# A sequential scan of Newton-Schulz steps: working on rows instead of turned columns, with the 512-wide momentum update behind the gram operation on VectorE

### What does this kernel compute?

```python
def _newton_schulz(G):
    a, b, c = (3.4445, -4.775, 2.0315)
    X = G.T / (jnp.linalg.norm(G) + 1e-07)
    A = X @ X.T
    Bm = b * A + c * (A @ A)
    return (a * X + Bm @ X).T

def step(carry, inp):
    S, m = carry
    xi, ki, qi, di = inp
    eps = di / (1.0 + di * jnp.sum(ki * ki, axis=-1, keepdims=True))
    err = jnp.einsum('bdn,bn->bd', S, ki) - xi
    grad = (eps * err)[..., None] * ki[:, None, :]
    m = BETA * m + grad
    S = S - ALPHA * jax.vmap(_newton_schulz)(m)
    y = jnp.einsum('bdn,bn->bd', S, qi)
    return ((S, m), y)
```

### Which lines change?

The momentum is kept turned only (`outer` and `m_b`, in turns), with the state pairs on partitions. The error stays in rows; VectorE multiplies it by a row of gains (`g_row`), and four matmuls over 32 rows each (`block_ones`) spread it over the partitions into four banks. VectorE reads these 512 columns twice: once for the products with the old momentum (`u_col`), and once for the new momentum, and the second of these two stands behind the operation that forms `gram`. The transposes, the copy of the turned momentum, the two matmuls that brought the error back to the inner rows and GpSimd's gradient go away. Products of k with the momentum (`mg_rows`) and, every second step, the rows of gains and inputs (`pair_rows`) are new on TensorE. The norm and its powers move to ScalarE and GpSimd. The loads of the gate half of the input projection and of the output projection come in permuted order; the round trip of the scaled keys through DRAM goes away.

```diff
@@ TensorE @@
-            e_bank, a_bank, mg_bank, sp_bank = bank[0], bank[1], bank[2], bank[4]
-            g2_bank, st_bank, mt_bank = bank[5], bank[6], bank[7]
+            e_bank, up_bank, y1_bank, st_bank = bank[4], bank[5], bank[6], bank[7]
+            eps_bank = bank[0][:, P:2 * P]
             flat_p = p_bd[:, :, :].rearrange("p n b -> p (n b)")
+            def next_rows(par, n):
+                return now_all[par][:, 0:n] if par == 0 else now_all[par][:, B:B + n]
+            def pair_rows():
+                for c in range(C):
+                    mm(eps_bank[32 * c:32 * c + ROWS, :], eps_in[:, c, :], ident[:, :], start=True, stop=True)
+                for c in range(C):
+                    last = mm(e_bank[32 * c:32 * c + ROWS, 0:P], x_in_rows[:, c, :], ident[:, :], start=True, stop=False,
+                              skip_group_check=True)
+                last.then_inc(pair_done, 1)
             def base_terms(kq_t):
                 for c in range(C):
-                    last = mm(e_bank[32 * c:32 * c + kq_t.shape[1], 0:P], kq_t, s_b[:, c, :], start=True, stop=False,
+                    last = mm(e_bank[32 * c:32 * c + ROWS, 0:P], kq_t, s_b[:, c, :], start=False, stop=False,
                               skip_group_check=True)
                 last.then_inc(base_ready, 1)
-            def minus_x(t):
-                mm(a_bank[:, 0:C * B], neg_ident[:, :], x_a[:, bass.ds(t, 1)].rearrange("p o c b -> p (o c b)"),
-                   start=True, stop=False, skip_group_check=True)
-            def to_inner():
-                mm(a_bank[:, 0:2 * C * B], e_c[:, :], pick[:, :], start=False, stop=True,
-                   skip_group_check=True).then_inc(a_ready, 1)
-            def s_update(cs):
+            def mg_rows(k_t, m_old, half):
+                for c in range(C):
+                    mm(e_bank[32 * c:32 * c + 2 * B, P + half * P:2 * P + half * P], k_t, m_old[:, c, :], start=False, stop=False,
+                       skip_group_check=True)
+            def s_update(m_old, cs):
                 for c in cs:
-                    last = mm(st_bank[:, c * P:(c + 1) * P], flat_p, m_b[:, c, :], start=False, stop=False,
+                    last = mm(st_bank[:, c * P:(c + 1) * P], flat_p, m_old[:, c, :], start=False, stop=False,
                               skip_group_check=True)
                 return last
...
-            base_terms(kq[:, 0, :])
-            with pe.Fori(0, L // 2) as i:
-                for par in range(2):
-                    t = i * 2 + par
-                    pe.wait_ge(mb_ready, LEAD + t)
+            mm(e_bank[:, :], flat_p, zeros, start=True, stop=True, skip_group_check=True)
+            pe.wait_ge(pair_ready, 1)
+            pair_rows()
+            base_terms(first_kq[:, :])
+            with pe.Fori(0, L // PAIR) as i:
+                for par in range(PAIR):
+                    t = i * PAIR + par
+                    m_old = m_t[1 - par]
                     pe.wait_ge(wbd_ready, LEAD + t)
                     for c in range(C):
-                        last = mm(e_bank[32 * c:32 * c + B, 0:P], w_bd[:, :], m_b[:, c, :], start=False, stop=True,
-                                  skip_group_check=True)
+                        last = mm(e_bank[32 * c:32 * c + 2 * B, 0:P], w_bd[par][:, :], m_old[:, c, :], start=False,
+                                  stop=True, skip_group_check=True)
                     last.then_inc(err_ready, 1)
-                    pe.wait_ge(y_saved, LEAD + t)
-                    minus_x(t)
-                    pe.wait_ge(e_copied, t + 1)
-                    to_inner()
+                    pe.wait_ge(g_ready, t + 1)
+                    for c in range(C):
+                        last = mm(bank[c][:, 0:P], block_ones[32 * c:32 * c + ROWS, :], g_row[32 * c:32 * c + ROWS, :],
+                                  start=True, stop=True)
+                    last.then_inc(gs_ready, 1)
+                    pe.wait_ge(mg_ready, t + 1)
+                    pe.wait_ge(gsq_ready, t + 1)
+                    mm(y1_bank[:, 0:2], block_ones[:, :], mg_gg, start=True, stop=True).then_inc(gg_ready, 1)
                     pe.wait_ge(pbd_ready, LEAD + t)
                     pe.wait_ge(sb_ready, LEAD + t)
-                    s_update((0,))
-                    pe.wait_ge(g_ready, t + 1)
-                    for c in range(C):
-                        last = mm(mg_bank[32 * c:32 * c + B, 0:P + B], m_g[:, c, N, :],
-                                  m_g[:, c, :, :].rearrange("p n b -> p (n b)"), start=True, stop=True,
-                                  skip_group_check=True)
-                    last.then_inc(mg_ready, 1)
-                    s_update((1, 2))
-                    pe.wait_ge(ur_ready, t + 1)
-                    mm(sp_bank[:, 0:N + 1], spread_u[:, :], u_row[:, :], start=True, stop=True).then_inc(spread_ready, 1)
-                    s_update((3,)).then_inc(s_ready, 1)
-                    def turn_m(c):
-                        return nc.tensor.transpose(mt_bank[:, c * P:(c + 1) * P], m_a[c], ident[:, :])
-                    pe.wait_ge(ma0_ready, LEAD + t + 1)
-                    turn_m(0)
-                    pe.wait_ge(ma_ready, t + 1)
-                    for c in range(1, C - 1):
-                        turn_m(c)
+                    s_update(m_old, (0, 1, 2))
+                    pe.wait_ge(eye_ready, t + 1)
+                    mm(up_bank[:, 0:N], block_ones[:, :], u_eye[:, :], start=True, stop=True).then_inc(ur_ready, 1)
+                    s_update(m_old, (3,)).then_inc(s_ready, 1)
+                    pe.wait_ge(trace_ready, t + 1)
+                    pe.wait_ge(kbd_ready, t + 1)
+                    pe.wait_ge(gram_ready, t + 1)
+                    mm(y1_bank[:, N:2 * N], k_bd[:, :, :].rearrange("p n b -> p (n b)"), gram[:, :],
+                       start=True, stop=True).then_inc(y1_ready, 1)
+                    pe.wait_ge(mb_ready, t + 1)
+                    if par == 1:
+                        pe.wait_ge(pair_ready, i + 2)
+                        pe.wait_ge(yt_ready, i + 1)
+                        pair_rows()
+                    pe.wait_ge(sb_ready, LEAD + t + 1)
+                    base_terms(next_rows(par, ROWS))
+                    mg_rows(next_rows(par, 2 * B), m_t[par], 1 - par)
                     pe.wait_ge(bd_ready, t + 1)
-                    mm(g2_bank[:, 0:N], gram_bd[:, :, :].rearrange("p n b -> p (n b)"), gram[:, :],
+                    mm(up_bank[:, 2 * N:3 * N], gram_bd[:, :, :].rearrange("p n b -> p (n b)"), gram[:, :],
                        start=True, stop=True).then_inc(gram2_ready, 1)
-                    turn_m(C - 1).then_inc(mt_ready, 1)
-                    pe.wait_ge(sb_ready, LEAD + t + 1)
-                    pe.wait_ge(now_ready, t + 1)
-                    base_terms(now[par][:, F_KQ.start:F_KQ.start + 32])
...
@@ VectorE @@
...
+            def invert(half, t):
+                v.reciprocal(inv_den[:, half], den_a[:, bass.ds(t, 1)].rearrange("p o c b -> p (o c) b")).then_inc(recip_ready, 1)
+            def turn_y(i):
+                dve.wait_ge(gated, LEAD + i)
+                v.transpose(y_t[:, :], e_bank[:, 0:P]).then_inc(yt_ready, 1)
+            def step(par, t, i):
+                if par == 1:
+                    invert(1, t + 2)
+                dve.wait_ge(err_ready, t + 1)
+                dve.wait_ge(eps_moved, i + 1)
+                v.scalar_tensor_tensor(g_row[:, :], e_bank[:, 0:P], phase[:, par:par + 1], eps_row[:, :],
+                                       ALU.mult, ALU.mult).then_inc(g_ready, 1)
+                dve.wait_ge(g_ready, t + 1)
+                v.tensor_tensor_reduce(junk_g[:, :], e_bank[:, P + par * P:2 * P + par * P], g_row[:, :], 1.0, 0.0,
+                                       ALU.mult, ALU.add, mg_col).then_inc(mg_ready, 1)
+                if par == 0:
+                    invert(0, t + 2)
+                else:
+                    turn_y(i)
+                dve.wait_ge(gs_ready, t + 1)
+                v.tensor_tensor_reduce(junk_u[:, :, :], spread_banks[:, :, 0:P], m_t[1 - par][:, :, :], 1.0, 0.0,
+                                       ALU.mult, ALU.add, u_col).then_inc(u_ready, 1)
+                dve.wait_ge(u_ready, t + 1)
+                dve.wait_ge(ggrow_ready, t + 1)
+                v.scalar_tensor_tensor(u_eye[:, :], col_mask, u_col, gg_row[:, :], ALU.mult, ALU.add).then_inc(eye_ready, 1)
+                dve.wait_ge(now_ready, t + 1)
+                dve.wait_ge(ur_ready, t + 1)
+                dve.wait_ge(gramu_ready, t + 1)
+                v.scalar_tensor_tensor(gram[:, :], up_bank[:, 0:N], now[par][:, F_COL], gram_u[:, :],
+                                       ALU.mult, ALU.add).then_inc(gram_ready, 1)
+                v.scalar_tensor_tensor(m_t[par][:, :, :], spread_banks[:, :, 0:P], now[par][:, F_COL], m_t[1 - par][:, :, :],
+                                       ALU.mult, ALU.add).then_inc(mb_ready, 1)
```

(149 more changed lines are left out.)

352 lines of the change are left out of this document (119 added, 233 removed).

### What does the profiler show before the change?

How to read it: one execution, slowest core, us unless ns; L and a number is a source line. 1 busy time by engine, 2 the same in 40 slices (tenths; PEclk the granted TensorE clock), 3 DMA queues, 4 the chain that set the end, 5 groups by cost and what they waited for, 6 DMA issues and landing times.

```text
span 1310.1 us, 25223 instructions
## 1 busy us (share of the span) xinstructions
PE 1187.4 (91%) x7419; PEld 793.8 (61%) x7419; DVE 815.3 (62%) x3916; ACT 331.3 (25%) x679; POOL 441.8 (34%) x755
## 2 busy tenths in 40 slices
PE   4869999999999999999999999998999999899993
PEld 2336666666666666666666666675666666655552
DVE  5496777677776777777677677754666555542224
ACT  1161212122121221212212122102444444431221
POOL 0004445544455444544445544420111111120112
PEclk9885656556665566566566556579999999979997
DMA  3027000000000000000000000005000000510112
GB/s 125 1 105 292 0 0 0 0 0 0 0 0 0 0 0 0 0 0 0 0 0 0 0 0 0 0 1 210 19 19 18 18 18 0 208 62 17 36 44 73
DMA packets 12392, 41.41 MB, mean 32 GB/s; under 512 B 3073, under 2 KB 6897, under 8 KB 10545
## 3 DMA queue, kind: packets, MB, share of 16 engines
q1 hardware_dynamic: 10256, 35.61, 7.5%
q0 software_dynamic: 2112, 5.51, 1.3%
HBM read 37.38 MB, written 5.56 MB: 33 GB/s over the span
## 4 chain that ended last, share of the span: by engine, by line
PE 70%; DVE 17%; ACT 6%; issue 5%; DMA 2%; POOL 0%; POOLq 0%; DVEq 0%; SPq 0%; ACTq 0%
PE bank L494 14%; PE bank L591 7%; PE bank L530 5%; PE bank L516 5%; PE bank L541 3%; ACT m_b L1292 3%; PE bank L575 3%; PE bank L549 3%; PE bank L484 3%; PE bank L489 3%; PE bank L599 3%; PE bank L762 2%; PE bank L537 2%; PE bank L729 2%; PE bank L787 2%
## 5 line engine op out<-in xcount | busy, mean ns | idle before, releaser
L494 PE MATMUL bank<-m_b,p_bd 128*128 128x128 f32 x904 | 297.4, 457 | 0.5 <-ACT m_b L1292 0.5
L494 PEld LDWEIGHTS bank<-m_b,p_bd 128*128 128x128 f32 x904 | 219.1, 316 | 47.7 <-issue 46.7
L1440 POOL TENSOR_TENSOR outer<-m_g,arena 128x512 f32<-128x512 f32 x112 | 141.1, 1260 | 274.3 <-DVE m_g L947 274.3
L1286 ACT ACTIVATE cols<-cols 128x1 f32<-128x1 f32 x112 | 22.7, 203 | 514.1 <-DVE cols L969 514.1
L541 PE MATMUL bank<-ident,m_g 128*128 128x128 f32 x448 | 144.1, 419 | 0.0
L1447 POOL TENSOR_TENSOR m_g<-m_g,outer 128x384 f32<-128x384 f32 x112 | 123.7, 1104 | 8.8
L1059 DVE TENSOR_REDUCE arena<-bank 112x1 f32<-112x375 f32 x128 | 70.0, 547 | 79.3 <-PE bank L591 78.5
L591 PE MATMUL bank<-tables,arena 128*112 128x375 f32 x256 | 104.6, 492 | 9.3 <-ACT arena L1318 7.1
L541 PEld LDWEIGHTS bank<-ident,m_g 128*128 128x128 f32 x448 | 101.1, 241 | 13.1 <-POOL m_g L1447 9.9
L1466 POOL TENSOR_TENSOR arena<-tables,small 128x448 f32<-128x448 f32 x32 | 29.8, 933 | 219.1 <-PE bank L591 177.2
L1292 ACT COPY m_b<-bank 128x512 f32<-128x512 f32 x112 | 65.6, 586 | 94.1 <-PE bank L541 94.1
(11 more groups left out here) (235 smaller groups left out, 2139.3 us busy)
## 6 DMA issues: line engine op xcount, KB each, us to landing
tables<-in_w_r SPq DMA_DIRECT2D x8, 1536.0 KB, 11.3
arena<-ks_dram SPq DMA_DIRECT2D x4, 1792.0 KB, 11.4
arena<-in_ctx_t SPq DMA_DIRECT2D x8, 375.0 KB, 3.1
rows_dram<-in_c_zero SPq DMA_DIRECT2D x1, 1792.0 KB, 16.5
arena<-rows_dram POOLq DMA_DIRECT2D x14, 128.0 KB, 2.3
out_dram<-w_out POOLq DMA_DIRECT2D x14, 128.0 KB, 2.0
arena<-in_w_shared SPq DMA_DIRECT2D x1, 1536.0 KB, 7.6
mask_i<-in_mask SPq DMA_DIRECT2D x8, 187.5 KB, 3.8
```

Of the source, the lines that this page charges most:

```text
L494: last = mm(st_bank[:, c * P:(c + 1) * P], flat_p, m_b[:, c, :], start=False, stop=False, skip_group_check=True)
L1440: nc.gpsimd.tensor_tensor(outer[:, :, :].rearrange("p c (n b) -> p c n b", b=B), spread(g_a, 2, N), spread(ks_all[:, bass.ds(t, 1), :].rea ...
```

### How fast was the old version?

| quantity | before |
|---|---|
| time, median of three runs | 1311.21 us |
| span of the profiled execution | 1310.1 us |
| TensorE busy | 1187.4 us (91%) |
| VectorE busy | 815.3 us (62%) |
| GpSimd busy | 441.8 us (34%) |
| ScalarE busy | 331.3 us (25%) |
| chain that ended last, TensorE's share | 70% |
| chain that ended last, VectorE's share | 17% |

### What was expected?

It took TensorE's in-order queue, mostly at the lower clock level, to bound the scan: 6.9 us of matmuls plus a 0.55 us wait make 7.4 against 7.12, 31 us over 112 steps, so 1342 us, range 1235 to 1410 us.

### Faster or slower?

New time over old: 1.0647, so slower.

The changed kernel takes 1396.01 us, the median of four runs (1394.84 to 1396.97), against 1311.01 us for four runs of the kernel before. The ratio is 1.0647, with a 95% interval of 1.0632 to 1.0662: 85 us slower.

A forecast was written before the change was run, and what follows sets the result against it.

The forecast's parts named there:

- A new step of 7.4 us at the lower level: Scan: about 6.9 us of TensorE matmuls plus a 0.55 us wait, against 7.12 us before.
- Its three terms of 2.9, 2.3 and 1.8 us: TensorE per scan step: five groups of quarter-wide matmuls 2.9 us, four full matmuls 2.3, four narrow ones 1.8.
- That the wait for the gain row can't be filled: Scan step on TensorE: the spread stands behind the gain row, a wait of 0.55 us that can't be filled.
- I expect 0.28 us more in each of 112 steps: Scan: 7.4 us a step against 7.12, 31 us in all.
- The way to the other side: Scan: TensorE granted the higher level more often, its queue no longer bounds, 1240 us; faster had chance 0.40.
- The chain of 5.5 us: Scan step: the dependent chain gets shorter, to about 5.5 us.
- the step of 6.2 us: Scan step if TensorE is granted the higher level more often: some 6.2 us, which gives 1240 us.
- Faster was given 0.40: Whole kernel: chances 0.40 for faster, 0.03 for the same, 0.57 for slower.
- The 512-wide update: VectorE in the scan step: some 0.75 us, runs under TensorE's matmuls and costs little.
- "A few us" for the stages around the scan: Stages before and after the scan: change by a few us.

The follow-up runs named there:

- the filled wait: Changed kernel plus one unused 128x128 matmul behind the error matmuls of every step, in TensorE's wait for the gain row: 1401.59 us.
- the kernel before with a wait opened: Kernel before without the matmul that subtracts the inputs, the gradient formed from the inputs instead: 1336.17 us, ratio 1.0195.

### Why was the prediction wrong?

The direction was right, the size was not: 31 us slower were forecast and 85 us measured.

The main cause of the measured outcome is TensorE's clock. The changed kernel runs its whole scan at the lower of the two levels (granted clock 0.50 throughout). A step then takes 7.42 us, where the kernel before, with its spells at the upper level (granted clock 0.59 from 300 to 450 us), took 6.84 us on average. This makes 65 of the 85 us: about 33 us because the queue is longer at the lower level (7.42 against 7.12 us), and 31 us because the spells are gone. Three table loads on ScalarE add 9 us, and the stages around the scan 10 us.

The matmuls that spread the gain row over the partitions move this clock. The change uses four matmuls over 32 rows each. With these four alone replaced by matmuls over all 128 rows (the wide spread), which add zeros and take longer at the same level, the granted clock of the scan rose to 0.79 to 0.83 and the kernel took 1309.4 to 1346.5 us in four runs (median 1332.5) in place of 1396.0. With TensorE's wait for the gain row filled as well, the clock was 0.91 and the time 1274.4 us, below the 1311 us of the kernel before.

The prediction's points, one by one:

- A new step of 7.4 us at the lower level, summed from groups of matmuls and one wait: right as a sum. It measured 7.00 and 7.86 us in turns, 7.43 on average. Part of that closeness is luck: the four full matmuls of the update of S held the queue about 2.06 us and not 2.3, and TensorE waits a further 0.23 or 0.16 us in each step, for ScalarE or VectorE, which the sum did not have. (Its three terms of 2.9, 2.3 and 1.8 us also add to 7.0 and not 6.9.) That TensorE's queue sets the step was right. That the wait for the gain row can't be filled was not: with the products of k with the momentum moved into it, a step fell by 0.42 us and the kernel took 1343.4 us, at the same clock of 0.50.
- "I expect 0.28 us more in each of 112 steps": this is the step that failed. It took 7.12 from 7.4, two steps at the lower level, and added the difference to an average of 6.84 us which held spells at the upper level. That assumes that the spells stay as they were. They vanished. The right difference is 7.42 less 6.84, 0.58 us a step and 65 us in all, of which 31 us are the lost spells.
- The way to the other side was a TensorE that is granted the upper level more often. As a mechanism it is real: with the wide spread and the filled wait a step takes 6.47 us on average, and the kernel gets faster than before. The chain of 5.5 us and the step of 6.2 us were worked out from no row; with the wide spread, steps wholly at the upper level took 5.84 and 6.21 us in turns. Faster was given 0.40 with nothing in the profile to say which way the clock would go, and it went the other way.
- The 512-wide update, priced at 0.75 us and said to run under the matmuls: right in the main. It took 0.74 us, and TensorE waited 0.16 us for it in every second step, 9 us in all. Put in front of the gram operation it made TensorE wait 0.52 us, and the kernel took 1436.1 us.
- "A few us" for the stages around the scan: 1.7 us ahead and 8.4 us behind. Missing from the sum were three steps of about 10 us, 9.0 us in all, in which ScalarE loads its table between two turns of its loop and the step now waits for it.

The Trainium skill, "TensorE: Matmul & The Clock Gate", section "Part 1: The HAM clock gate", says that the clock has two levels, 1.2 and 2.4 GHz, set by how busy TensorE has been. The two levels agree with the 0.50 and 1.00 read in stretches of 2 us. Busy time as the records give it does not sort these kernels: with the wait filled and the spread over 32 rows TensorE was busy 142.8 of 150 us at a clock of 0.52, with the spread over 128 rows and the wait open 126.5 of 150 us at 0.79. There the measurement decides.

What stays open is whether the matmuls over 32 rows hold the clock down, or whether too few full ones are left to raise it. The change also took the four transposes out of each step, and these used the whole array. The groups that used it, and the spread, from 300 to 450 us (instructions, busy time, mean ns), first two lines before, the others after:

```profile
L494 PE MATMUL bank<-m_b,p_bd 128*128 128x128 f32 x177 | 58.4, 457 | 0.0
L541 PE MATMUL bank<-ident,m_g 128*128 128x128 f32 x88 | 28.1, 418 | 0.0
...
L511 PE MATMUL bank<-outer,p_bd 128*128 128x128 f32 x80 | 24.0, 456 | 0.0
L511 PE MATMUL bank<-m_b,p_bd 128*128 128x128 f32 x80 | 24.0, 456 | 0.0
L540 PE MATMUL spread_banks<-g_row,block_ones 32*128 32x128 f32 x160 | 16.2, 496 | 10.3 <-DVE g_row L962 10.3
```

So the instructions of the full shape (128*128 128x128 in these lines) fell from 265 to 160, and the granted clock from 0.59 to 0.50. With the wait filled there were 198 (0.52), in the kernel before with a wait opened 255 (0.57), with the wide spread 352 (0.79), and with both the wide spread and the filled wait 424 (0.91). With the products of k with the momentum moved into the wait there were 175, and with the 512-wide update in front of the gram operation 152, both at 0.50. The count sorts all eight kernels by their clock, though it grows in part because a faster clock fits more steps into the stretch. It speaks for the second reading, and it is no proof: no run kept the spread over 32 rows and added as much full work elsewhere.

### What carries over to other kernels?

Before two step times are subtracted, look at the granted clock of both: an average that holds spells at the upper level can't be compared with a sum at the lower one. A matmul that is cut into quarters of the array can be cheaper by itself, as here 0.81 us against 2.07, and leave all the others at the lower level; where the granted clock reads 0.50 in a stretch in which TensorE bounds, try the full-height form with zeros before trimming the queue. And where a queue has one wait that can't be avoided, move into it work that is off the chain: here it gave back 0.42 us a step.

### What did the runs show of the hardware?

- More work made TensorE faster: the spread by four matmuls over 128 rows took 2.07 us at the lower level and 1.16 at the upper one, against 0.81 over 32 rows, and yet the kernel took 64 us less (median), with the granted clock of the scan up from 0.50 to 0.79 to 0.83.
- The useless matmul in the wait was worth nothing with the spread over 32 rows (+6 us), and 58 us by the medians with the one over 128 rows (33 us between the nearest runs). Effects on the clock don't add up as times do.
- Three kernels whose clock changed level in the scan scattered: four runs with the wide spread lie between 1309.4 and 1346.5 us, with the wait filled as well between 1264.4 and 1276.7, and with the wait filled alone between 1391.1 and 1407.2. Those of the changed kernel, all at the lower level, lie within 2.1 us. The kernel before had spells too, and its runs lie within 3.3 us.
- The four matmuls over 32 rows took 0.81 us at the lower level, where a group of four that is 16 columns wide took 0.63 and the same spread by four full ones 2.07. The eight instructions over 32 rows have 496 ns each in the trace, so they overlap.
